# Moving the gate's product and the last addition from DVE to POOL, behind the gathers and a pair of tiles later

### What is the reference?

```python
# x: (4, 32, 64, 64) float32; four residual steps, x = x + conv(group_norm(x))
x = x + L0(gn(x)); x = x + L1(gn(x)); x = x + L2(gn(x)); x = x + L3(gn(x))

def L3(x):                                  # the step that the change touches
    h = conv1x1(depthwise3x3(x))
    dsc = (h - mean_hw(h)) * rsqrt(var_hw(h) + eps)
    offset = conv3x3(dsc)                   # 18 channels: y and x for 9 taps
    dc = deform_conv(dsc, offset)           # bilinear samples, then 9 taps
    ln = layernorm_over_channels(dc) * g + b
    return dsc * sigmoid(ln)                # the gate
```

### What does the change do?

Product (`gate`) and addition (`result`) become POOL's. In POOL's loop they stand behind the gathers of both tiles of pair `i`, and treat pair `i - 3`; DVE treated pair `i - 2`. ACT's first activation of the sigmoid, which overwrites `att`, gets a wait for the product of the pair before. The branch for far offsets, which does not run on this input, is changed likewise.

```diff
 # POOL
+            def gate(p):
+                eng.wait_ge(att_ready, p + 1)
+                rows = pad_rows[:, bass.ds(p * 4 + 1, 4), 1:W + 1]
+                eng.tensor_tensor(prod.rearrange("p (r w) -> p r w", w=W), att.rearrange("p (r w) -> p r w", w=W), rows,
+                                  ALU.mult).then_inc(prod_ready, 1)
+
+            def result(p):
+                eng.wait_ge(prod_ready, p + 1)
+                xs = X[:, bass.ds(p * 256, 256)]
+                eng.tensor_tensor(xs, xs, prod, ALU.add).then_inc(out_ready, 1)
+                eng.wait_ge(out_ready, p + 1)
...
+            eng.wait_ge(norm_ready, 4 * CH)
             eng.wait_ge(idx_ready, 1)
...
-                with eng.Fori(1, PAIRS) as i:
+                for i in (1, 2):
+                    for u in range(2):
+                        gather_tile(i * 2 + u, u)
+                with eng.Fori(3, PAIRS) as i:
                     gather_tile(i * 2, 0)
                     gather_tile(i * 2 + 1, 1)
+                    gate(i - 3)
+                    result(i - 3)
+                for p in range(PAIRS - 3, PAIRS):
+                    gate(p)
+                    result(p)
 # ACT
-            def gate_exponent(p):
+            def gate_exponent(p, wait_gate=True):
                 eng.wait_ge(y_ready, p + 1)
+                if wait_gate:
+                    eng.wait_ge(prod_ready, p)
                 eng.activation(att, yl, ACT.Exp, bias=w("lnb"), scale=w("lng")).then_inc(exponent_ready, 1)
 # DVE: gate(p) and result(p) as above are removed, and
-                    if u == 0 and pair == 2 and s == 8:
-                        gate(i - 2)
-                    if u == 0 and pair == 2 and s == 9:
-                        result(i - 2)
...
-                gate(PAIRS - 2)
-                result(PAIRS - 2)
                 normed(PAIRS - 1)
-                gate(PAIRS - 1)
-                result(PAIRS - 1)
```

More of the change, by code:

```diff
@@ L502, in _ @@
                     gather_all(i * 2 + 1, 1)
+                    gate(i - 1)
+                    result(i - 1)
+                gate(PAIRS - 1)
+                result(PAIRS - 1)
         @block.scalar
@@ L747, in whole_tile, with norm_pair @@
                     copy_acc(t, u)
-                def norm_pair(p):
+                def norm_pair(p, wait_gate=True):
                     square(p)
@@ L752, in norm_pair @@
                     inverse_deviation(p)
-                    gate_exponent(p)
+                    gate_exponent(p, wait_gate)
                     gate_log(p)
@@ L760, in _ @@
                 whole_tile(1, 1)
-                norm_pair(0)
+                norm_pair(0, False)
                 with eng.Fori(1, PAIRS) as i:
@@ L1005, in normed @@
                                          op0=ALU.add, op1=ALU.mult).then_inc(y_ready, 1)
[L1007 to L1016, removed]
             def mixed_tile(i, u, pair=2):
@@ L1068, in norm_pair @@
                     normed(p)
-                    gate(p)
-                    result(p)
                 eng.wait_ge(p_copied_a, NT)
```

### What does the profiler show before the change?

How to read it: one execution, slowest core, us unless ns; L and a number is a source line. 1 busy time by engine, 2 the same in 40 slices (tenths; PEclk the granted TensorE clock), 3 DMA queues, 4 the chain that set the end, 5 groups by cost and what they waited for, 6 DMA issues and landing times.

```text
span 905.7 us, 25755 instructions
## 1 busy us (share of the span) xinstructions
PE 763.1 (84%) x10180; PEld 478.7 (53%) x10180; DVE 702.5 (78%) x975; ACT 584.0 (64%) x768; POOL 415.7 (46%) x439
## 2 busy tenths in 40 slices
PE   8798494369699708999999999999999999999996
PEld 7545384254399604545555555555555555555553
DVE  4696452079377827989899899899899899889986
ACT  3504552021434326888888889888879879879884
POOL 7000010000100074767767776776776776777640
PEclk9799878579899958999999999999999999999999
DMA  6000510200054593877886886886787787688650
GB/s 242 1 0 1 107 25 10 41 0 1 0 143 129 163 293 88 255 203 196 232 243 180 230 248 178 221 250 192 208 255 201 198 241 226 182 242 234 183 165 13
DMA packets 95206, 140.78 MB, mean 155 GB/s; under 512 B 42560, under 2 KB 79360, under 8 KB 90704
## 3 DMA queue, kind: packets, MB, share of 16 engines
q1 hardware_dynamic: 82272, 112.44, 42.9%
q0 software_dynamic: 12448, 25.35, 10.6%
q10 hardware_dynamic: 432, 2.21, 0.7%
HBM read 107.96 MB, written 13.63 MB: 134 GB/s over the span
## 4 chain that ended last, share of the span: by engine, by line
PE 65%; DVE 16%; ACT 7%; DMA 5%; issue 3%; SPq 3%; DVEq 0%; ACTq 0%
PE PS L1089 61%; DVE regH L979 4%; ACT regL L679 3%; DVE regL L1027 2%; DVE X L793 2%; PE PS L1387 2%; ACT regW L511 2%; DVE regW L1027 2%; PE PS L1286 2%; SPq L360 1%; DMA cst<-in_const 1%; DMA mix_swap<-regU 1%; ACT PAD L518 1%; DMA u_swap<-regU 1%; ACT regH L511 1%
## 5 line engine op out<-in xcount | busy, mean ns | idle before, releaser
L468 POOL DMA_INDIRECT regW<-patch_table,regW x384 | 383.8, 999 | 132.7 <-issue 107.3
L1089 PE MATMUL PS<-regL 64*128 64x384 f32 x1152 | 228.2, 511 | 18.7 <-DMA regW<-taps 18.7
L1027 DVE SCALAR_TENSOR_TENSOR regW<-regW,PS 128x768 f32<-128x768 f32 x192 | 180.3, 953 | 34.6 <-PE PS L1089 34.4
L1027 DVE SCALAR_TENSOR_TENSOR regL<-regL,PS 128x768 f32<-128x768 f32 x192 | 178.6, 954 | 34.9 <-PE PS L1089 34.6
L679 ACT ACTIVATE regL<-regW,spc 128x768 f32<-128x768 f32 x192 | 174.1, 926 | 46.0 <-PE PS L1089 31.4
L679 ACT ACTIVATE regW<-regW,spc 128x768 f32<-128x768 f32 x192 | 169.9, 925 | 27.5 <-PE PS L1089 23.0
L1089 PEld LDWEIGHTS PS<-regL 64*128 64x128 f32 x1152 | 101.9, 188 | 91.2 <-issue 21.6
L1089 PE MATMUL PS<-regL,regW 64*128 64x384 f32 x384 | 87.9, 535 | 34.6 <-DVE regL L1027 20.9
L1089 PE MATMUL PS<-regL,spc 128*32 128x128 f32 x2560 | 110.4, 277 | 0.2 <-DVE regL L1027 0.2
L1089 PEld LDWEIGHTS PS<-regL,spc 128*32 128x32 f32 x2560 | 80.4, 109 | 52.2 <-issue 50.6
L979 DVE TENSOR_REDUCE regH<-regW 128x192 f32<-128x768 f32 x64 | 96.6, 1509 | 0.0
(11 more groups left out here) (128 smaller groups left out, 784.1 us busy)
## 6 DMA issues: line engine op xcount, KB each, us to landing
regW<-positions SPq DMA_DIRECT2D x32, 1536.0 KB
regL<-positions SPq DMA_DIRECT2D x64, 288.0 KB
patch_table<-regL SPq DMA_DIRECT2D x35, 256.0 KB, 3.2
regW<-patch_table,regW POOLq DMA_INDIRECT x384
regL<-positions SPq DMA_DIRECT2D x64, 96.0 KB
regW<-taps SPq DMA_DIRECT2D x64, 88.0 KB
regL<-taps SPq DMA_DIRECT2D x32, 160.0 KB
regL<-taps SPq DMA_DIRECT2D x32, 144.0 KB
```

The source lines that it names most:

```text
L468: eng.indirect_dma_start(G[:, u, q * 128:(q + 1) * 128], None, table_d, bass.IndirectOffsetOnAxis(ap=slot[:, u, q:q + 1], axis=0)).then_in ...
L1027: eng.scalar_tensor_tensor(out=e, in0=e, scalar=1.0, in1=PS[:, 2 * v:2 * v + 2, 0:GN], op0=ALU.min, op1=ALU.mult).then_inc(z_ready, 1)
L1089: return eng.matmul(out, lhsT, rhs, start=start, stop=stop)
```

### What were the times without the change?

| | |
|---|---|
| median of 3 runs | 907.66 us (906.73 to 908.2) |
| the profiled execution | 907.7 us |
| its span | 905.7 us |
| PE busy in the span | 763.1 us (84%) |
| DVE busy | 702.5 us (78%) |
| ACT busy | 584.0 us (64%) |
| POOL busy | 415.7 us (46%) |
| chain that ended last | PE 65%, DVE 16%, ACT 7% |

### What was expected?

PE and DVE were taken to bound the tile loop together. ACT's new wait, 11.8 us in 13 pairs, added 153 us, and PE's clock, net of savings, 8 us: 1069 us, range 1040 to 1100.

### What happened to the run time?

Run time went up by 20.0%.

The changed kernel takes 1090.08 us (median of 4 runs, 1085.67 to 1090.52) beside 907.19 us for the kernel before: a ratio of 1.2004, 95% interval 1.197 to 1.2037. It is slower by 182.9 us.

The account below looks back on a forecast made before the run.

Parts of the forecast that it names:

- the stall: ACT's sigmoid at step 1 waits for POOL's product; DVE's step 2 comes 11.8 us later, 13 times: 153 us.
- what follows it: After the wait: PE's lowered clock, net of DVE's saving and some catching up, put at 8 us in all.
- The main cause: ACT, in program order, waits for a product behind POOL's gathers for tile 2i + 1: about 15 us each pair.
- the terms given: From the product's end, about 665.8: ACT's exponential 0.59 us, a copy and a hat about 1.4, step 2 near 667.9.
- another POOL operation: POOL's 0.595 us for 128 columns, doubled to estimate the product, besides 0.30 us of issue.
- a lowered clock: PE idles some 10 us a pair; its clock of 0.50 afterwards may add 0 to 2.5 us a pair.
- DVE's saving: Two short operations leave DVE once a pair, little of it on the path; netted within the 8 us.
- DVE's relief: Two short operations off DVE once a pair; if only this counts, the time is about 902 us.
- The rival: Gathers run further ahead, products precede ACT's request: about 902 us; no own chance, faster overall 0.02.

### Why was the prediction right on the whole, and where its sum was not?

The forecast was 1069 us (1040 to 1100); measured were 1090.08. That the total fell into the range is partly luck: of the three parts below, the stall was put 22 us too high, what follows it 37 us too low, and the end, 6.5 us, was left out.

**The main cause is what it named.** ACT keeps its program order; at step 1 of the 12 steps of a pair's first tile it must now wait for a product that POOL issues only behind the second tile's 12 gathers, and those cannot begin before DVE's last sum over the buffer that they refill. In the changed kernel ACT stands 13 times for about 14 us (181.6 us in total), and a pair of tiles takes 48.18 us instead of 34.61. Adding such a wait alone to the kernel before, with product and addition left on DVE, gave 1076.98 us: 170 of the 183 us. Moving the product between the two tiles' gathers, same work on POOL, gave 914.96 us.

The Trainium skill says of the queues of ScalarE, VectorE and GpSimdE that they "are strict FIFO" (PSUM — Partial Sum Buffer, Engine vs sequencer instructions). The trace agrees: in one such wait of the changed kernel ACT stood idle for 13.83 us with hats (the factors that DVE multiplies) to make behind the activation that waited.

**The stall was sized a little high.** Forecast: DVE's step 2 comes 11.8 us late in each pair (the terms given add up to 11.7). Measured: 10.1 us (18.46 us from the sum to step 2, before 8.35). The product takes 0.69 us, not the 1.2 us estimated from another POOL operation. From the copy of the indices to the product pass 15.7 us instead of 16.7: in the stretch read before, one gather took 1.63 us and the others some 0.94, while in the stretch shown after all do; and the product follows the last gather at once, not 0.30 us later.

**What follows the stall was sized far too low.** This is the step that failed: the sum ended at DVE's step 2 and allowed 8 us in all behind it, for a lowered clock, net of DVE's saving and of catching up. Measured were 13.57 - 10.1 = 3.5 us a pair, 45 us. Seen from PE, a cycle is 9.6 us idle and then 37.7 or 39.8 us of work to the next stall; with PE kept busy through the wait (100 extra matmuls, clock 1.0, ACT well ahead) that work took 34.8 us. So 2.9 to 5.0 us a pair are lost after the restart.

The larger part is ACT's pace, which the forecast gave no term: ACT comes out of its wait with no hats made ahead, and until its copy at step 7 the chain runs through ACT. PE comes to the matmuls behind that copy 5.83 us after its restart (650.54 to 656.37, and 697.83 to 703.66), against 2.26 us with ACT well ahead; 1.5 us of it PE stands waiting for the copy (20.0 us in all). The clock, at 0.50 when PE resumes, costs nothing up to there: with 40 extra matmuls PE resumed at 1.0 and again needed 5.83 us. A cycle whose clock is back by then takes 47.3 us, 2.6 more than 34.61 and the stall of 10.1; in 13 pairs that makes some 34 us, by estimate.

The low clock costs where it lasts beyond step 7, in five of twelve cycles, which take 1.4 to 2.1 us more, some 9 us in all by estimate. Two cycles show it: busy time by stretch of the changed kernel, PE, PEld, DVE, ACT, POOL, then the granted clock.

```profile
654.00:656.00 2.00, 0.90 (x4) 0.00 (x0) 2.00 (x3) 2.00 (x5) 0.00 (x0) 0.65 0.96 237
656.00:658.00 2.00, 1.63 (x30) 1.18 (x32) 0.95 (x2) 1.27 (x4) 0.00 (x0) 1.00 0.65 224
...
706.00:708.00 2.00, 2.00 (x12) 0.62 (x10) 1.13 (x2) 2.00 (x3) 0.00 (x0) 0.50 0.92 346
708.00:710.00 2.00, 2.00 (x28) 1.46 (x28) 2.00 (x3) 2.00 (x3) 0.00 (x0) 0.50 0.94 258
710.00:712.00 2.00, 2.00 (x34) 1.02 (x30) 2.00 (x3) 1.18 (x3) 0.21 (x1) 1.00 0.35 99
```

After the restart at 649.5 the clock is back between 654 and 656 and the cycle takes 47.3 us; after that at 696.8 it is back only at about 710, and the cycle takes 49.4. The longer stretch at 0.50 goes with 2.1 us. The sizes of the two parts rest on these cycles and not on a run that changes one alone: with the 40 extra matmuls the clock fell later, behind a longer wait for that copy (3.49 us), and the time was 1091.58 us.

**The end was not forecast.** Once POOL makes the last addition, its closing drain of 7.99 us follows it; 6.5 us of that lie on the path, where before the drain was over at 880 of 905.7 us.

**DVE's relief brings no gain in the loop.** With the product between the two tiles' gathers, so with the wait gone and DVE relieved, a pair takes 34.62 us, before 34.61. No run took the two operations off DVE without giving them to POOL.

**The rival,** products ready before ACT asks and about 902 us, has its condition met in the run with the product between the gathers, and the time was still 915, not 902, for these last two reasons: the end, and no gain from DVE.

**A second queue was set to do the same,** which the forecast did not see. SP's store of the finished pair stands ahead of the second tile's loads and waits for POOL's addition. In the changed kernel ACT's wait hides it nearly all (ACT waits 5.2 us for those loads). With ACT's sigmoid moved to the second tile, where it no longer waits, the kernel got slower still, 1138.32 us, ACT and PE waiting 180 and 190 us for loads. With the store also moved behind those loads it took 915.82 us, POOL's late product and all. So the late place costs nothing by itself but POOL's drain at the end; the two early askers cost the time. How much SP's store would cost with ACT's wait kept, or gain if moved alone, was not run.

### What carries over to other kernels?

Before an operation is moved to an engine that has time to spare, write down at which point of that engine's queue it comes, what the work ahead of it waits for, and who needs its result in program order, stores and buffers that are overwritten included. A result a pair later is harmless only if every consumer asks a pair later too. Where an engine must wait, carry the sum on past its restart: it has lost its lead, and the others go at its pace until it has it again. An engine that ends late also brings its closing work to the end of the program.

### What did the runs show of the hardware that was not expected?

- POOL's drain at the end of the program took 7.99 us in the changed kernel and in all five other runs in which POOL made the last addition just ahead of it, and 17.99 us in the kernel before, where it began at 862.0 and was hidden.
- A product of 128 x 256 float32 from two SBUF inputs took 0.69 us on POOL and 0.43 us on DVE, a ratio of 1.6. The Trainium skill has POOL's `tensor_tensor` of two inputs at about 2.6 cycles an element, and an add of 2048 elements at 1.96 times DVE's time (GPSIMD Engine Reference, 3.1 Elementwise — side-by-side cycle accounting); the traces agree in direction, with a smaller ratio for this product of 256.
- PE's granted clock was at 0.50 (1.2 GHz) after a wait of 9.6 us. In the run with 40 extra matmuls it fell behind a wait of 3.5 us that followed work at 1.0: in one cycle it was 0.50 when PE worked again (701.90), in another still 1.00 in 750 to 751 and 0.50 in 752 to 753.
